# Node search of a graph network in batches of three, with the order of two gathers on GpSimd exchanged

## The edit

A batch has three columns rather than six, so 34 batches take the place of 17. In GpSimd's loop the third-level lists of batch q-1 are fetched ahead of the second-level lists of batch q. The functions that are called are the same.

```diff
 S1, S2, S3 = 75, 55, 100
-Q = 6
+Q = 3
 NC = 102
...
             fetch(0, nodes2, D["samples"], block1, block1_known, nodes2_in)
             with pool.Fori(1, NQ) as q:
+                fetch(q - 1, nodes3, blocks3, block2, block2_known, nodes3_in)
                 fetch(q, nodes2, D["samples"], block1, block1_known, nodes2_in)
-                fetch(q - 1, nodes3, blocks3, block2, block2_known, nodes3_in)
             fetch(NQ - 1, nodes3, blocks3, block2, block2_known, nodes3_in)
```

## The computation

```python
edge_index_t = jnp.stack([src, dst], axis=1)
h = jnp.maximum(_layernorm(x, axis=-1), 0.0)
x = x + _L0_gnn_ref(h, edge_attr_64, ..., edge_index_t)    # gated MLP of each edge, segment_sum by dst
h = jnp.maximum(_layernorm(x, axis=-1), 0.0)
x = x + _L1_gnn_ref(h, ..., src, dst)                      # attention: softmax over the edges of each dst
```

## Where the time went without the edit

| what | value |
|---|---|
| median time | 5879.6 us |
| the profiled execution's own time, its span | 5877.77 us, 5875.9 us |
| busy over the span: PE, DVE, ACT, POOL | 19%, 74%, 49%, 62% |
| first gather of the search, last gather | 69.0 us, 640.7 us |
| slices of 147 us in which PE is busy six tenths or more | the first nine |

### One profiled run, no edit

One profiled execution on the slowest core, in us unless ns is written; L12 is line 12 of the kernel. 1 busy time (PEld: TensorE's weight loads), 2 busy tenths in 40 slices (PEclk: granted clock), 3 DMA queues, 4 the chain that ended last, 5 costly groups with the idle time before them and its releaser, 6 DMA issues. The chain is left out here.

```text
span 5875.9 us, 43858 instructions
## 1 busy us (share of the span) xinstructions
PE 1110.9 (19%) x8383; PEld 496.9 (8%) x8383; DVE 4330.2 (74%) x4052; ACT 2901.8 (49%) x3362; POOL 3616.1 (62%) x3752
## 2 busy tenths in 40 slices
PE   6666888883200000000000000000000000000000
PEld 2222333332200000000000000000000000000000
DVE  5665777776547787887787878788788877787782
ACT  5565788881024444444444444444444444444440
POOL 2444100004777777777777777777777777777756
PEclk9888999995555555555555555555555555555555
DMA  6555677773222333333333333333333333333322
GB/s 181 168 173 165 215 236 237 236 237 89 58 72 77 83 83 83 83 83 83 83 78 78 83 83 83 83 83 83 83 83 77 79 82 83 83 83 83 83 55 53
DMA packets 315379, 632.93 MB, mean 108 GB/s; under 512 B 113557, under 2 KB 118775, under 8 KB 315106
## 3 DMA queue, kind: packets, MB, share of 16 engines
q1 hardware_dynamic: 193456, 507.80, 27.1%
q0 software_dynamic: 119776, 124.71, 11.3%
q10 hardware_dynamic: 2128, 0.23, 0.0%
HBM read 393.02 MB, written 239.40 MB: 108 GB/s over the span
## 5 line engine op out<-in xcount | busy, mean ns | idle before, releaser
L929 POOL DMA_INDIRECT se<-s_proj,idx x3168 | 2991.0, 944 | 965.5 <-issue 958.8
L947 ACT ACTIVATE held_ps<-r_keep 128x1536 f32 (+1 forms) x135 | 196.3, 1454 | 1451.1 <-DVE z L1030 1422.2
L1168 PE MATMUL a_ps<-r_ident,r_state 128*4 128x128 f32 x1 | 0.4, 374 | 4115.2 <-DVE drop L1197 4115.2
L1030 DVE TENSOR_TENSOR z<-se,held_ps 128x1536 f32<-128x1536 f32 x135 | 369.7, 2739 | 456.4 <-DMA se<-s_proj,idx 419.3
L994 ACT ACTIVATE arows<-work_ps 128x1632 f32<-128x1632 f32 x135 | 206.8, 1532 | 740.8 <-DVEq L1066 740.8
L1055 DVE TENSOR_TENSOR wse<-se,ex_ps 128x1536 f32<-128x1536 f32 x135 | 373.6, 2767 | 204.2 <-ACT ex_ps L985 204.2
L1063 DVE TENSOR_TENSOR_SCAN work_ps<-work_ps,wse 128x1632 f32<-128x1632 f32 x135 | 481.4, 3566 | 4.7
L283 PE MATMUL v_ps<-hidden,r_w2g 64*64 64x512 f32 x1616 | 453.9, 633 | 117.9 <-ACT gate L336 113.6
L403 DVE TENSOR_TENSOR_SCAN sums<-keepb,sums,msg 128x1024 f32<-128x1024 bf16 x201 | 470.5, 2341 | 0.0
L326 ACT ACTIVATE hidden<-h_ps,r_b1g 128x1024 f32<-128x1024 f32 x404 | 458.3, 1135 | 13.9 <-PE h_ps L272 13.3
L1024 DVE TENSOR_TENSOR_SCAN held_ps<-held_ps,rnew 128x1536 f32<-128x1536 f32 x135 | 454.3, 3365 | 4.6
(11 more groups left out here) (185 smaller groups left out, 4172.1 us busy)
## 6 DMA issues: line engine op xcount, KB each, us to landing
states<-arows SPq DMA_DIRECT2D x135, 864.0 KB, 6.9
rs<-sums SPq DMA_DIRECT2D x135, 768.0 KB, 5.2
edges<-in_edge_attr SPq DMA_DIRECT2D x202, 512.0 KB, 4.0
sums<-rows SPq DMA_DIRECT2D x402, 256.0 KB
keepb<-keep SPq DMA_DIRECT2D x404, 128.0 KB, 3.0
se<-s_proj,idx POOLq DMA_INDIRECT x3168
x_tile<-in_x SPq DMA_DIRECT2D x14, 224.0 KB, 2.8
s_proj<-sr SPq DMA_DIRECT2D x14, 224.0 KB, 3.0
```

What stands on the lines that cost most here:

```text
L929: pool.indirect_dma_start(out=se[b][:, k, :], out_offset=None, in_=D["s_proj"], in_offset=bass.IndirectOffsetOnAxis(ap=node[:, k:k + 1], a ...
L1030: nc.vector.tensor_tensor(z[b][:, :, :], se[b][:, :, :].rearrange("p k f -> p f k"), rneg, ALU.subtract).then_inc(z_ready, 1)
```

## A guess before measuring

VectorE's waits for third-level lists, starving ScalarE and TensorE, were taken to hold up the edge stage. 5879.6 us less 187 of stalls plus 5 for a nearly full VectorE gave 5698 us, range 5682 to 5735.

## Timing with the edit

The kernel now needs 3.2% less time.

The changed kernel takes 5691.2 us (median of eight runs, 5688.7 to 5692.8) against 5881.2 us before (5878.5 to 5884.5): the ratio is 0.9677, with an interval of 0.9666 to 0.9687. It is 190 us faster. The profiled executions' spans are 5688.6 and 5875.9 us, 187.3 us apart.

A forecast was written before the change was run, and what follows sets the result against it.

The forecast's parts named there:

- 5.53 us a block where nothing holds it up: Edge stage: without the search a block takes 5.53 us, with VectorE busy 4.1 us of it.
- a loss of 187 us: Edge stage during the search: stalls cost 187 us by blocks done; 57.1 blocks due in 316 us took 480.
- That no wait would be left: VectorE's list waits in the search: third-level gathers end after 8.4 us of 16.6 allowed, second-level after 17 of 22.
- The nearly full VectorE: VectorE in the search: a level adds about one microsecond, 5.2 us within 5.53, over 102 blocks; may give back 5 us.
- The way to a slower kernel: Search: lists late again in each body, 34 waits of 11 us, adding 187 us, to 6067 us; chance of slower 0.02.

## Afterwards

### Why the prediction was right, and where its reasons were loose

**The main cause.** VectorE does the edge stage in bodies of four blocks. In each body it also searches the first level of one batch of columns, the second level of the batch before it and the third level of the one before that, and GpSimd gathers the lists for the second and the third. Before, VectorE stopped in each of 17 bodies for the lists of the third level, 200.7 us in all, because twelve gathers stood between its first level and its third. Those waits are gone after the change, and with them 187 us of the span. It is shown by the kernel before with batch and order as they were and the third level of a batch searched one whole body later, for which its lists and block numbers have two tiles each: 5700.8 against 5879.1 us, 178 of the 190 us that the change brings. No wait for third-level lists is left there; the 23.6 us of waits that are left are for second-level ones.

**What bounds the stage.** The forecast was 5.53 us a block where nothing holds it up, and a loss of 187 us, counted from the blocks done in three windows. After the change a block takes 5.53 us in the search as behind it, and the two profiled spans lie 187.3 us apart. The medians of eight runs lie 190 us apart, and runs of one kernel spread over 4 to 6 us, so the agreement to a microsecond is luck; the size is not. Counting the loss by blocks was better than taking the waits' 200.7 us, part of which VectorE made up afterwards: before, a wait of 12.57 us cost a body 12.0 us.

**That no wait would be left.** This held, with a margin. The forecast let the three third-level gathers end 8.4 us behind the second level, with their reader 16.6 us behind it, and the second-level gathers end 17 us behind it, with 22 us allowed. In the timeline after, the third-level ones ended 6.45 us behind it (307.30 to 313.75 us) and their reader came at 322.88; the second-level ones ended 11.97 us behind it (319.27 us) and their reader came at 328.30. The forecast left out the time from the end of a gather until its list has landed, which was 1.7 to 4.0 us where VectorE stood waiting for it; the margins were wide enough to hold that too. With all third-level gathers issued twice the time stayed at 5692.7 us, so the margin is real.

**The nearly full VectorE.** The forecast gave back 5 us for it. This term was mis-sized: a block took 5.53 us with the search as without it, and nothing was given back. In the timeline after, a block with the second level takes VectorE 5.15 us (302.15 to 307.30 us), and it has 5.53 us for it.

**The way to a slower kernel** was 34 late lists instead of 17 of them. The batch of three with the old order did just that in part: 33 waits, 212.5 us together, and a gain of 37 us only. It did not come to a slower kernel, since each turn lost 5.1 us rather than 12. With the new order there was no such wait at all.

**What the forecast did not ask** is what each half was worth. The order alone brought 105 us, the batch alone 37, both 190: more than the sum, as each leaves one loop too long. In the old order with batches of three, six gathers stand between first and third level. In the new order with batches of six, twelve stand between one second level and the next, and the wait moves there (75.7 of 99.4 us). Only with both are the six gathers of a body done in time for both readers, with 22.1 us to a body. The figures set down for the halves and for a third level one block later were all too fast (measured 36 to 94 us beyond their slow ends). The forecast of the whole change needed no size of a wait in the new kernel, only that none was left; that is why it came out where these did not. The timelines show three pieces that were mis-sized:

- Behind a wait, blocks pass at 4.25 us and not at 5.53, so in the batch of three with the old order a reader two blocks later comes only 8.5 us later (332.63 to 341.13 us).
- A list lands 1.8 us behind its gather while the DMA engines are 22% busy (345 to 350 us before), but 3.74 us behind it in the batch of three with the old order (317.38 to 321.12 us), where they were 62% busy (315 to 322 us). With the order alone it was 2.85 us at 77% (330.0 to 332.9 us), for the shorter lists of the second level. That the load is the reason was not tried by itself.
- A gather is held up behind some of VectorE's instructions: one that starts under the running sum took 2.49 us, one beside an idle VectorE 0.94. In a faster stage more of them are: twelve took 18.6 us before, and 21.4 us with the order alone.

The Trainium skill has a rule for the last point. "SBUF — State Buffer", section "Who interferes with whom", says that a VectorE instruction with two inputs in SBUF contends with a GpSimd instruction that reads SBUF, and that the order of issue decides which of two waits. The traces agree where the gather is the later one, with the 2.49 and 0.94 us above. They do not show it where VectorE is the later one: 67 running sums that began while a gather was under way (80 to 830 us after) took 2.34 us like the others, and began 0.60 us behind the start of the copy before them like the others. The longer gathers cost no time here once they were early enough.

### What to carry to other kernels

Where an engine works through its program in order and waits in it for what another engine fetches, write down the loop: from the result that starts the fetches, through the fetches, to their reader and on to that result again. The gain of a shorter fetch, another order or a later reader is what it takes off that loop down to the undisturbed time of the body, and no more. Count the way back at the rate of the engine behind a stop (4.25 us a block here, not 5.53), and the fetches at their price in the faster stage (21.4 us for twelve, not 18.6); halves of a change may then bring little alone (105 and 37 us of 190), and moving the reader a whole body away, with a second buffer, can bring nearly as much as both (178 us).

### What the runs showed of the hardware

The time of one gather depends on what VectorE does when it starts. From 150 to 461 us of the kernel before, 72 gathers that started while VectorE stood idle took 0.94 to 0.96 us. The 18 that started during the running sum (both inputs in SBUF, 2.34 us) took 2.48 or 2.49 us, and the 18 during the product (both inputs in SBUF, 1.23 us) took 1.23 to 1.48 us. In the timeline before, the gather that starts at 331.02 us ends at 333.51, 0.75 us behind the end of the running sum (330.42 to 332.76). With the order alone, from 80 to 560 us, 18 that started during the copy out of PSUM (17 of them in its first tenth of a microsecond, as the product ended) and 22 that started during a reduction of the search (one input, in SBUF) took 0.94 or 0.95 us. Ten started during a comparison of the search (both inputs in SBUF, 0.78 us): one 0.09 us behind its start took 1.50 us, again ending 0.80 us behind the comparison, and those late in it 0.94. So the running sum, the product and the comparison, with two inputs in SBUF each, held gathers up, and the copy and the reduction did not; the number of inputs was not varied by itself.

The instructions of VectorE did not get longer beside gathers: the running sum has a mean of 2341 ns in both kernels, whether a gather was under way when it began or not.
